# Layer 1's attention: two key blocks share a transposed tile, ten tiles a head in place of fourteen

**Profile.** One profiled execution on the slowest core, in us unless ns is written; L12 is line 12 of the kernel. 1 busy time (PEld: TensorE's weight loads), 2 busy tenths in 40 slices (PEclk: granted clock), 3 DMA queues, 4 the chain that ended last, 5 costly groups with the idle time before them and its releaser, 6 DMA issues. The chain is left out here.

```text
span 1861.8 us, 28199 instructions
## 1 busy us (share of the span) xinstructions
PE 1689.3 (91%) x8934; PEld 1325.4 (71%) x8934; DVE 1056.8 (57%) x2338; ACT 806.0 (43%) x1791; POOL 648.5 (35%) x634
## 2 busy tenths in 40 slices
PE   4979999967999947999999999999999999999666
PEld 3845555455777725888888888888888888888554
DVE  3476777375555473655645646555455555556463
ACT  3137777743222232533534544444444435344342
POOL 3023212142333222533533542534344426334232
PEclk9979999988999969999999999999999999999878
DMA  3632211022112021000000000010000000000101
GB/s 114 131 68 42 32 26 20 2 86 80 46 39 75 0 68 40 23 7 29 23 6 28 23 6 28 23 34 6 23 28 23 6 28 23 17 0 12 58 24 45
DMA packets 64144, 64.66 MB, mean 35 GB/s; under 512 B 6740, under 2 KB 43346, under 8 KB 64061
## 3 DMA queue, kind: packets, MB, share of 16 engines
q1 hardware_dynamic: 64078, 63.85, 12.9%
HBM read 51.71 MB, written 11.69 MB: 34 GB/s over the span
## 5 line engine op out<-in xcount | busy, mean ns | idle before, releaser
L1190 POOL TENSOR_TENSOR a_probs<-a_probs,a_rinv 128x128 f32<-128x128 f32 (+7 forms) x256 | 285.9, 1149 | 593.9 <-DVE a_rinv L1382 593.9
L1399 DVE TENSOR_TENSOR a_pt_l<-bank,a_pt_h 128x256 fp32r<-128x256 f32 (+1 forms) x448 | 219.8, 498 | 384.3 <-ACT a_pt_h L1301 378.2
L1301 ACT ACTIVATE a_pt_h<-bank 128x256 fp32r<-128x256 f32 (+1 forms) x448 | 199.3, 445 | 533.9 <-PE bank L1539 532.7
L1343 DVE CUSTOM_DVE_ANT_0 a_probs<-slot,mask 128x1024 f32<-128x1024 f32 (+7 forms) x256 | 191.8, 752 | 57.1 <-PE slot L392 53.2
L1539 PE MATMUL bank<-ident,a_probs 128*128 128x128 f32 x1152 | 205.1, 278 | 15.4 <-DVE a_pt_l L1399 8.3
L841 DVE CUSTOM_DVE_ANT_0 a_junk<-slot,mask 128x128 f32<-128x128 f32 (+7 forms) x256 | 181.0, 752 | 58.9 <-PE slot L863 57.6
L1264 ACT ACTIVATE a_probs<-a_probs,a_low 128x1024 f32<-128x1024 f32 (+7 forms) x256 | 197.8, 777 | 19.2 <-DVE a_low L1343 16.0
L825 ACT ACTIVATE a_pt<-bank 128x512 f32<-128x512 f32 (+3 forms) x384 | 161.4, 498 | 56.4 <-PE bank L890 53.8
L1539 PEld LDWEIGHTS bank<-ident,a_probs 128*128 128x128 f32 x1152 | 143.1, 142 | 55.7 <-DVE a_pt_l L1399 23.1
L392 PE MATMUL bank<-a_pt_h,a_vh 128*128 128x256 f32 (+1 forms) x448 | 178.2, 398 | 0.0
L392 PE MATMUL slot<-a_kh,a_qh 128*128 128x512 f32 (+3 forms) x384 | 133.7, 348 | 12.7 <-DVE a_vt L1355 5.5
(11 more groups left out here) (303 smaller groups left out, 3676.5 us busy)
## 6 DMA issues: line engine op xcount, KB each, us to landing
wq_raw<-in_L_attn_w_q SPq DMA_DIRECT2D x32, 256.0 KB, 6.2
a_wo_raw<-in_L_attn_w_o SPq DMA_DIRECT2D x32, 256.0 KB
f_raw<-in_L_ffn_qweight_gu SPq DMA_DIRECT2D x80, 64.0 KB, 2.2
a_q_stack<-q_parts SPq DMA_DIRECT2D x30, 128.0 KB
f_raw<-in_L_ffn_qweight_down SPq DMA_DIRECT2D x10, 256.0 KB, 3.4
q_first<-q_parts SPq DMA_DIRECT2D x18, 128.0 KB, 4.6
acc<-in_L_attn_resid SPq DMA_DIRECT2D x2, 1024.0 KB
q_parts<-p_rh SPq DMA_DIRECT2D x8, 256.0 KB, 3.9
```

The source lines that it names most:

```text
L1190: pool.tensor_tensor(block_of(u, b), block_of(u, b), rinv[:, u % NB, b:b + 1].to_broadcast([P, width(u, b)]), ALU.mult).then_inc(norm_done, 1)
L1301: act.activation(pt_h[:, n % 4, c:HALF], tbank[n % 2][:, c:HALF], ACT.Copy).then_inc(pt_hi, 1)
L1343: dve.tensor_tensor_reduce(block_of(u, b), slot_of(n)[:, 0:w], mask[:, T - w:T], 1.0, 3e38, ALU.add, ALU.min, low[:, i, b:b + 1]).then_inc ...
L1399: dve.tensor_tensor(pt_l[:, n % 4, c:HALF], tbank[n % 2][:, c:HALF], pt_h[:, n % 4, c:HALF].bitcast(F32), ALU.subtract).then_inc(pt_lo, 1)
```

**Starting point.**

| what | value |
|---|---|
| time, median of 3 runs | 1863.45 us (1862.88 to 1869.68) |
| the profiled execution | 1863.53 us, its span 1861.8 us |
| granted TensorE clock, mean of the span | 0.957 |
| stretch of the change, 744 to 1745 us | 1001 us, granted clock 1.00 |
| busy in it: TensorE (PE) | 976.74 us |
| weight loads (PEld) | 828.47 us |
| VectorE (DVE) | 558.09 us |
| ScalarE (ACT) | 454.69 us |
| GpSimd (POOL) | 417.86 us |
| `pt_h` copies, whole kernel | 448, 199.3 us, 445 ns each |
| `pt_l` subtractions, whole kernel | 448, 219.8 us, 498 ns each |
| transposes of probabilities | 1152, 205.1 us |

**Computes.**

```python
def _L1_attn_ref(hidden_states, w_q, w_k, w_v, w_o):
    q = (hidden_states @ w_q).reshape(B, S, Hkv, g, D)
    k = (hidden_states @ w_k).reshape(B, S, Hkv, D)
    v = (hidden_states @ w_v).reshape(B, S, Hkv, D)
    scores = jnp.einsum('bqhgd,bkhd->bhgqk', q, k) * scale
    scores = jnp.where(causal, scores, -jnp.inf)
    probs = jax.nn.softmax(scores.astype(jnp.float32), axis=-1).astype(q.dtype)
    attn = jnp.einsum('bhgqk,bkhd->bqhgd', probs, v)
    return attn.reshape(B, S, Hq * D) @ w_o
...
x = x + _layernorm(_L0_attn_ref(_layernorm(x), ...))
x = x + _layernorm(_L0_ffn_ref(_layernorm(x), ...))
x = x + _layernorm(_L1_attn_ref(_layernorm(x), ...))
x = x + _layernorm(_L1_ffn_ref(_layernorm(x), ...))
```

**Patch.** Key blocks that only some of the unit's queries see fill half a tile or less. Two of them now share one tile: (2,3), (4,5), (6,7) in the even unit and (4,5) in the odd one, which makes 5 steps and 5. `pieces` tells where each lies in the tile. The transposes and the products with V are the same in number and width; there is one copy to `pt_h` and one to `pt_l` per tile. The items are put in other steps, as there are fewer: the four W items, one to a step before, stand two and two in steps 3 and 4.

```diff
@@ -916,20 +916,19 @@
     AHEAD = 2
     NB = 2 * AHEAD
     BLOCKS = ((0, 1, 6, 7), (2, 3, 4, 5))
-    KBS = (8, 6)
+    TILES = (((0,), (1,), (2, 3), (4, 5), (6, 7)), ((0,), (1,), (2,), (3,), (4, 5)))
+    KBS = tuple(len(t) for t in TILES)
     TURN = GH * sum(KBS)
     LAG = 2
     first_tile = [sum(KBS[v % 2] for v in range(u)) for u in range(UNITS + 3)]
 
     def scores_at(u):
 
-        if not one:
-            return ((0, 2, 4, 6), (0, 1, 3, 4))[u % 2]
-        if u in (UNITS // 2, UNITS):
-            return 0, 1, 2, 3
-        if u == UNITS - 3:
+        if u == UNITS // 2 or u == UNITS - 3:
             return 0, 0, 1, 1
-        return ((1, 3, 5, 6), (0, 1, 3, 5))[u % 2]
+        if u == UNITS:
+            return 0, 0, 1, 2
+        return ((1, 2, 3, 4), (0, 1, 1, 3))[u % 2]
 
     INVERT_AT = (0, 0) if one else (2, 1)
     NORM_AHEAD = 1
@@ -950,10 +949,10 @@
         if one and u == UNITS - 2 and has_next:
             out[4].append(("VT", 0))
         if one and u == UNITS:
-            out[0].append(("V", 0))
-            out[3].append(("V", 1))
+            out[1].append(("V", 0))
+            out[2].append(("V", 1))
         if one and u in (UNITS // 2, UNITS):
-            for c, t in enumerate((4, 5, 6, 7)):
+            for c, t in enumerate((3, 3, 4, 4)):
                 out[t].append(("W", (4 if u == UNITS else 0) + c))
         if not one and u in (UNITS - 1, UNITS):
             out[2].append(("R", u - (UNITS - 1)))
@@ -1067,7 +1066,18 @@
         width = lambda u, b: (BLOCKS[u % 2][b] + 1) * P
         offset = lambda u, b: sum(width(u, a) for a in range(b))
         block_of = lambda u, b: probs[u % NB][:, offset(u, b):offset(u, b) + width(u, b)]
-        tile_col = lambda u, kb: sum(q < kb for q in BLOCKS[u % 2]) * P
+        first_query = lambda u, kb: sum(q < kb for q in BLOCKS[u % 2])
+
+        def pieces(u, t):
+
+            kbs = TILES[u % 2][t]
+            if len(kbs) == 1:
+                return [(kbs[0], first_query(u, kbs[0]), first_query(u, kbs[0]) * P)]
+            return [(kbs[0], first_query(u, kbs[0]), 0), (kbs[1], first_query(u, kbs[1]), (4 - first_query(u, kbs[0])) * P)]
+
+        def columns(u, t):
+            kb, q, c = pieces(u, t)[-1]
+            return slice(pieces(u, t)[0][2], c + (4 - q) * P)
 
         def out_view(t, j, u):
 
@@ -1295,10 +1305,10 @@
                             for it in late:
                                 item(g, place, it)
                             late = []
-                        n, c = first_tile[u] + kb, tile_col(u, kb)
+                        n, cols = first_tile[u] + kb, columns(u, kb)
                         act.wait_ge(turned, g * TURN + (n + 1))
                         act.wait_ge(pv_done, g * TURN + (n + 1))
-                        act.activation(pt_h[:, n % 4, c:HALF], tbank[n % 2][:, c:HALF], ACT.Copy).then_inc(pt_hi, 1)
+                        act.activation(pt_h[:, n % 4, cols], tbank[n % 2][:, cols], ACT.Copy).then_inc(pt_hi, 1)
                         if one and kb == LAG - 1 and u:
                             high_out(g, place, u - 1)
                         for it in [it for it in its if it[0] in "KQV"] + late:
@@ -1394,10 +1404,10 @@
                         for it in its:
                             if it[0] == "S":
                                 item(g, place, it, g * HIS + his)
-                        n, c = first_tile[u] + kb, tile_col(u, kb)
+                        n, cols = first_tile[u] + kb, columns(u, kb)
                         dve.wait_ge(pt_hi, g * TURN + (n + 1))
-                        dve.tensor_tensor(pt_l[:, n % 4, c:HALF], tbank[n % 2][:, c:HALF],
-                                          pt_h[:, n % 4, c:HALF].bitcast(F32), ALU.subtract).then_inc(pt_lo, 1)
+                        dve.tensor_tensor(pt_l[:, n % 4, cols], tbank[n % 2][:, cols],
+                                          pt_h[:, n % 4, cols].bitcast(F32), ALU.subtract).then_inc(pt_lo, 1)
                         if one and kb == LAG - 1 and u:
                             low_out(g, u - 1)
                         v = u + NORM_AHEAD
@@ -1505,39 +1515,41 @@
                     mm.then_inc(slot_full, 1)
 
                 def times_v(g, place, u, kb):
-                    n, j, s, c = first_tile[u] + kb, u // 2 % GH, u % 2, tile_col(u, kb)
+                    n, j, s = first_tile[u] + kb, u // 2 % GH, u % 2
+                    parts = pieces(u, kb)
+                    half = next((b // 4 for b, _, _ in parts if b in (0, 4)), None)
                     pe.wait_ge(pt_lo, g * TURN + (n + 1 + 2))
-                    if kb in (0, 4) and one and u == UNITS:
-                        pe.wait_ge(slot_free, read(g, place_turn[("V", kb // 4)]))
-                    if kb in (0, 4) and one and place is place_start:
-                        pe.wait_ge(slot_free, read(g, place_start[("V", kb // 4)]))
+                    if half is not None and u == UNITS:
+                        pe.wait_ge(slot_free, read(g, place_turn[("V", half)]))
+                    if half is not None and place is place_start:
+                        pe.wait_ge(slot_free, read(g, place_start[("V", half)]))
                     if kb == 0 and one:
                         pe.wait_ge(out_lo, g * OUTS + (u + 1))
                     if kb == 0 and not one:
                         pe.wait_ge(kv_split, g * 8 + (2 * (u // 2 + 1) + 1))
                         if j == 0:
                             pe.wait_ge(out_scaled, g * OUTS + (u % UNITS + 1 + (OUTS if u >= UNITS else 0)))
-                    ph, pl = pt_h[:, n % 4, c:HALF], pt_l[:, n % 4, c:HALF]
-                    if one:
-                        pairs = three(vh[:, kb, :], vl[:, kb, :], ph, pl)
-                    else:
-                        pairs = [(v_pad[:, kb, j, :], ph), (v_pad[:, kb, j, :], pl)]
-                    first = kb == 0 and (one or j == 0)
-                    final = kb == KBS[s] - 1 and (one or j == GH - 1)
-                    products(pe, obank[s][:, c:HALF], pairs, first, final).then_inc(pv_done, 1)
+                    for b, q, c in parts:
+                        cols = slice(c, c + (4 - q) * P)
+                        first = b == 0
+                        final = b == TILES[s][-1][-1]
+                        mm = products(pe, obank[s][:, q * P:HALF], three(vh[:, b, :], vl[:, b, :], pt_h[:, n % 4, cols], pt_l[:, n % 4, cols]),
+                                      first, final)
+                    mm.then_inc(pv_done, 1)
 
                 def unit(g, place, has_next, u):
 
                     for kb, its in enumerate(steps(u, has_next)):
                         for it in its:
                             item(g, place, it)
-                        n, c = first_tile[u] + kb, tile_col(u, kb)
+                        n = first_tile[u] + kb
                         if kb == 0:
                             pe.wait_ge(norm_done if one else exp_done, g * (4 * UNITS) + 4 * (u + 1))
                         pe.wait_ge(pt_lo, g * TURN + (n + 1))
-                        for b in range(c // P, 4):
-                            t = pe.transpose(tbank[n % 2][:, b * P:(b + 1) * P],
-                                             block_of(u, b)[:, kb * P:(kb + 1) * P], ident[:, :])
+                        for k, q, c in pieces(u, kb):
+                            for b in range(q, 4):
+                                t = pe.transpose(tbank[n % 2][:, c + (b - q) * P:c + (b - q + 1) * P],
+                                                 block_of(u, b)[:, k * P:(k + 1) * P], ident[:, :])
                         t.then_inc(turned, 1)
                         if kb >= LAG:
                             times_v(g, place, u, kb - LAG)
```

**Effect.** The kernel now needs 3.4% more time.

| | before | after |
|---|---|---|
| time, median of 4 runs each | 1863.16 us (1861.64 to 1869.68) | 1928.89 us (1922.70 to 1930.02) |
| ratio | | 1.0338, 95% interval 1.0317 to 1.0359 |
| span of the profiled execution | 1861.8 us | 1927.7 us |

What follows compares the result with a forecast made beforehand. TensorE was taken to bound the stretch, busy 977 of 1001 us. Lost 57 + 7 us, won 5 + 12 + 8, so about 39 us slower: 1902 us, range 1880 to 1925.

Steps and rivals of the forecast that it cites:

- The main cause: W items: with two in a step, both slots stay full until VectorE has written that step's pt_l; 57 us lost.
- The size of the stalls: TensorE idle about 2.1 us ahead of the third W, 1.7 ahead of the next unit's scores; 57 us in 15 units.
- V, forecast 7 us: The second V item has the same slot trouble as W: about 1 us more in each of seven groups.
- What was won: TensorE idle time saved: 5 us of earlier W waits, 12 of the waits for pt_l, 8 at other items.
- The other 8: Idle time of TensorE at items other than the transposes that wait for pt_l: 8 us to be won.
- The step that failed: TensorE's clock behind the stalls: the prediction has no term for it and counts only the idle time.
- The strongest case against, 1845 us: VectorE need not hold the slots so long, only pt_l waits go: about 1845 us; chance of faster by over 0.5%: 0.06.

**Why the prediction was right in its direction and too low in its size.**

The prediction was 1902 us, with a range of 1880 to 1925; the kernel took 1928.9, 66 us more than before where 39 were forecast.

**The main cause was named rightly: W in pairs, read too late by VectorE.** In the changed kernel the four parts of the output projection (W, 12 matmuls each) stand two to a step, in 15 units. They fill both PSUM slots, and VectorE adds them to `acc` only after the `pt_l` of the same step, which needs transposes that TensorE reaches after both. TensorE then stands idle for 2.02 us ahead of the third W and for 1.59 us ahead of the next scores, 54.1 us in 30 stalls. When VectorE read W ahead of `pt_l`, and nothing else was changed, the kernel took 1860.6 us in place of 1928.9. When the old kernel, with its fourteen tiles, got W in pairs and nothing else, it took 1924.8 us in place of 1865.4. The two runs show that neither the tiles nor the pair by itself is what is slow, but the pair together with VectorE's order.

On this the Trainium skill, page "Trainium Architecture — The Big Picture", section "Inside one NeuronCore", says that each engine runs its own stream of instructions and meets the others only at semaphores. The trace agrees: VectorE idled 5.33 us, for the last 3.8 of them with a full slot in front of it, because its stream had another instruction first.

**The size of the stalls: forecast 57 us, 52 net of the 5 that were there before; measured 57 net (the weight loads' wait for `acc`, 61.9 less 5.0).** A stall of 2.1 us and one of 1.7 were forecast in each of the 15 units (the terms of the first, added up as they stand, give 2.2); the matmuls stood idle for 2.02 and 1.59. But a stall costs a little more than it shows as idle, as the first matmul behind it also starts slowly (the next one follows after 0.33 us and not 0.23): the second stall alone is worth 27.3 / 15 = 1.8 us in the kernel's time.

**V, forecast 7 us, measured about 10.** The second of the two items that transpose V, once in each of seven groups, now stands one step behind the first, whose slot VectorE empties late: 12.7 us of waits for `a_vl` and 1.6 for the scores' slot, where there were 4.7 before.

**What was won: forecast 20 us beside the 5, measured about 15.** The weight loads' wait for `pt_l` fell by 14.3 us, where 12 were forecast. The other 8 did not come: the wait for `a_vt` (6.9 us before) went, but new waits of 4.8 us ahead of the first W and 2.8 us behind a Q took its place. In the run in which W is read early the stretch is 996.8 us against 1001.2: a gain of 4.4 us. With the 5.0 us of `acc` waits that went too, the V term (+10) and three more drops of the clock than before (+5) set aside, the rest of the change is worth 4.4 - 5.0 + 10 + 5, some 14 us; the 66 us of the changed kernel, less its other terms, leave about 16.

**The step that failed: the clock behind the stalls.** The prediction's sum priced each stall at its idle time and took full clock behind it, a term put at nothing without a reason. In the trace the granted clock falls to its lower level, 1.2 GHz, behind seven of the fifteen first stalls and three of the seven waits for V, for about 3.4 us each, which costs 1.7 us a time; less the one drop that the kernel before has too, that is nine drops and 15 us. This is counted from the rows of one execution of each kernel; no run changed the clock by itself. It is over half of the 27 us that the forecast fell short by; the rest is about 5 us in the stalls, 3 in V and 5 in the gain that was put too high. Together: 57 + 10 + 15 - 15 = 67 us, where 66 were measured.

The Trainium skill, page "TensorE: Matmul & The Clock Gate", section "Why this matters for your kernels", warns of idle gaps between bursts of matmuls, behind which TensorE falls to half rate. The trace agrees in kind, not in size: the clock fell behind gaps of 2.02, 1.68 and 1.46 us, shorter than those of the warning, and the measurement decides. It did not fall behind every one. The gap of 1.59 us between the fourth W and the scores never brought a drop, in the two kernels that have it, nor did the thirty gaps of 1.46 and 1.71 us of the old kernel with W in pairs. So the length of a gap alone did not decide here; what does was not tried further.

**The strongest case against, 1845 us,** was that VectorE would not hold the slots as long as its order suggests. It fell: the slots were held to within about a tenth of a microsecond of the time read from its order. Its number was too good as well, since even with these stalls taken away the kernel takes 1860.6 us; the gains that were forecast, 12 and 8 us, would give 1843.

**What to carry to other kernels.**

When items that share a small ring of buffers are moved closer together, write down for each buffer which instruction empties it, and what stands ahead of that instruction in its engine's own order. If that is something the producer does only after its next item, the ring is full until then, and the reader's order can weigh more than what the change saves: here 68 us against some 15. And price a stall of TensorE above its idle time: a gap of 2 us cost 1.7 us more whenever the clock fell behind it, seven times in fifteen. Look also at what an item that is moved away leaves behind: in the old kernel the two steps that lost their W gained waits of 0.6 and 0.7 us.

**What was not expected of the hardware.**

Drops of the clock came behind single gaps as short as 1.68 us, in a stretch of which TensorE was busy for 93%. Two more, one in the kernel before and one in the changed kernel with only the first pair read early, came behind a gap of 1.46 or 1.45 us that a second one of 0.40 followed. In one and the same loop the same gap brought a drop in some turns and none in others (seven of fifteen at 2.02 us). The kernel with W in pairs on the old tiles had thirty such gaps, half of 1.46 and half of 1.71 us, and no drop behind any of them. Each drop lasted about 3.4 us, with matmuls of 512 columns 0.43 us apart in place of 0.23.
